# First LayerNorm and in_proj in halves of two chunks, in_wT in two loads, masks ahead of weight copies, later weights loaded behind the next rows

## The chip, the cores and the metric

The kernel runs on the 8 cores of one Trainium2 chip, two dies of four cores. 32 sequences of 512 tokens are shared out, four to a core; every core runs the same program on its own sequences, and no core talks to another. The metric is the device time of the slowest core, in microseconds (us); the time of the kernel before is the median of three runs.

## The reference

```python
h = weight[x] * keep_mask[x]                       # rows of 256
def attn(n):                                       # n = layernorm(h)
    x_and_res = n @ in_proj_w.T                    # 512 columns of u, 256 of res
    u = conv4_causal(u, conv_w) + conv_b           # along the tokens, per channel
    delta = softplus(u @ dt_proj_w.T + dt_proj_b)
    y = scan(state = 0.9 * state + 0.1 * u * sigmoid(delta))
    return y @ out_proj_w.T + res
h = h + attn(layernorm(h))
q = mx_quantize(layernorm(h))                      # fp6 grid, blocks of 32
h = h + q @ mx_quantize(ffn_w).T + ffn_b
```

Everything is float32. A core computes this for four sequences of 512 tokens, so each matrix product has 512 tokens on one side and weights of 256 to 768 columns on the other.

## The kernel before

A sequence is 4 chunks of 128 tokens. The rows are gathered by an indirect DMA for each chunk (GpSimd's queue, L303), multiplied by their keep value on ScalarE (`mask_rows`, L493), normalised, turned by TensorE so that channels lie on the partitions, and from then on a tile is 128 channels by 512 tokens: 4 tiles of u (m = 0 to 3). TensorE's products with float32 accuracy are three products of two parts, hi and lo: ScalarE makes hi (a copy into the fp32r format), VectorE or GpSimd makes lo (the difference), for the activations (nT, u, g) and for the weights (in, dt, ow, ffn). The weights come from DRAM through SyncE's queue and are split once, during the first sequence.

The order of all work is written out by hand, for each engine a list of calls, with semaphores between engines; there is no scheduler. An engine works its list strictly from the top, and a wait holds all that is behind it. The four sequences overlap: while TensorE does dt_proj of one, the next one's rows are gathered, masked and normalised.

The stretch that the change touches is the first sequence and the beginning of the second:

- SyncE loads ids, in_wT whole (768 KB, into the space of g), small, and, behind chunk 1 and chunk 3 of the first rows, dt_wT in quarters; then at once out_wT, ffn_b and ffn_w.
- GpSimd gathers the four first chunks and two of the next sequence, then computes 1/sqrt(var) as a power (`first_inverse_root`, L309), for chunks 0 to 2 and for chunk 3, then in_lo of the second half of in_wT (L396), then gathers on.
- ScalarE makes in_hi (L470, one instruction of 1536 columns), masks, normalises chunk 0 (L509), and makes nT_hi for three chunks and for one (L522). VectorE takes the statistics (L768, L775), normalises chunks 1 to 3 (L783), makes in_lo of the first half (L709) and nT_lo (L790).
- TensorE waits for chunk 1, does nine products of the identity with itself (`WARM_UP`, L1298), turns the chunks (L1035) and does in_proj: tile 0 in two parts of 384 and 128 tokens (L1094, L1097, L1102), tiles 1 to 3 whole (L1126, L1127, L1133). Then dt_proj of the first sequence (L1148, L1149, L1154), with the turning of the second sequence's chunks before its last quarter (L1052), then in_proj of the second sequence, and `out_proj` (L1182, L1183, L1186).
- The convolution of a tile is one first tap on ScalarE (L535, out of PSUM) and three taps on VectorE (L806), each waiting for the one before. Then ScalarE makes u_hi (L542) and GpSimd u_lo (L346). `weight_neighbours` (L724 to L741) on VectorE starts the rounding of ffn_w, before nT_lo of the second sequence (L795).

TensorE's in_proj of the second sequence writes psU, out of which nT_lo has been made:

```python
                if s == 1 and m == 0:

                    pe.wait_ge(nT_lo_ready, 1)
```

After that, and until the last sequence, TensorE's list is long products with other engines' work beside it: merge (L1238) is the last step before the final rounding and the last linear layer.

Of the kernel before, what the change touches and what calls it, by code (L numbers as in the profile page):

```python
# [28 lines left out]
ALU = mybir.AluOpType  # L29
# [3 lines left out]
P = 128  # L33
# [19 lines left out]
def lm_tower_kernel(nc, x, table, in_wT, small, dt_wT, out_wT, ffn_w, ffn_b, out):  # L53
# [14 lines left out]
    with ExitStack() as ctx:  # L68
# [9 lines left out]
        def sems(name, count):  # L78
# [63 lines left out]
        ids_loaded, in_loaded, small_loaded, ow_loaded, bias_loaded, ffn_loaded = (  # L142
            sem(n) for n in ("ids_loaded", "in_loaded", "small_loaded", "ow_loaded", "bias_loaded", "ffn_loaded"))
# [3 lines left out]
        in_hi_ready, in_lo_ready = sem("in_hi_ready"), sems("in_lo_ready", KD)  # L147
# [11 lines left out]
        first_stats, first_aggr, first_var, first_rstd, first_nmr, first_n1, first_turned, first_nT_hi, first_nT_lo = (  # L159
            sem(n) for n in ("first_stats", "first_aggr", "first_var", "first_rstd", "first_nmr", "first_n1",  # L160
                             "first_turned", "first_nT_hi", "first_nT_lo"))
# [37 lines left out]
        def first_part(part):  # L199
            return slice(0, C - 1) if part == 0 else slice(C - 1, C)  # L200
# [50 lines left out]
        def _(sp):  # L251

            sp.dma_start(ids[:], x).then_inc(ids_loaded, 16)
            sp.dma_start(in_stage, in_wT.rearrange("(k p) o -> p k o", p=P)).then_inc(in_loaded, 16)
            sp.dma_start(smalls[:], small).then_inc(small_loaded, 16)
            for half in range(2):

                sp.wait_ge(first_gathered[1 if half == 0 else C - 1], 16)
                for k in range(M)[half_span(half)]:
                    sp.dma_start(dt_stage[:, k, :], dt_wT[k * P:(k + 1) * P]).then_inc(dt_loaded[half], 16)  # L260
            sp.dma_start(ow_stage[:], out_wT.rearrange("(k p) o -> p k o", p=P)).then_inc(ow_loaded, 16)
            sp.dma_start(bias[:], ffn_b.partition_broadcast(P)).then_inc(bias_loaded, 16)
            sp.dma_start(fw, ffn_w.rearrange("(t p) k -> p t k", p=P)).then_inc(ffn_loaded, 16)
# [21 lines left out]
        def _(pool):  # L285
# [20 lines left out]
            def first_inverse_root(part):  # L306
# [68 lines left out]
            def add_bias(s):  # L375
                pool.wait_ge(n2_ready, s + 1)
# [25 lines left out]
            pool.wait_ge(bias_loaded, 16)  # L402
# [4 lines left out]
            dt_proj_lo(2)  # L407
            inverse_root1(1)
# [57 lines left out]
        def _(act):  # L466

            def in_proj_hi():
                act.wait_ge(in_loaded, 16)
                act.activation(in_hi[:], in_stage, ACT.Copy).then_inc(in_hi_ready, 1)  # L470
# [47 lines left out]
            def first_split_nT():  # L518
                for part in range(2):
                    t = first_tokens(part)  # L520
                    act.wait_ge(first_turned, part + 1)
                    act.activation(nT_hi[:, 0, :, t], first_psum(part)[:, :, t], ACT.Copy).then_inc(first_nT_hi, 1)  # L522
# [501 lines left out]
        def _(pe):  # L1024
# [277 lines left out]
            for m in range(1, M):  # L1302
                in_proj(0, m)
# [117 lines left out]
```

## Time and profile before

| | us |
|---|---|
| median of 3 runs (157.61, 157.93, 159.16) | 157.93 |
| the profiled execution | 157.74 |
| its longest span, first to last instruction (core 4) | 155.9 |
| its shortest span (core 1) | 151.3 |
| TensorE busy on core 4 | 142.6 |
| VectorE, GpSimd, ScalarE busy on core 4 | 117.7, 90.8, 82.5 |

Spans are counted on each core from its own first instruction; the rows below give times in that count. A row of a timeline is the start, the length from the first start to the last end, the engine and line, what is written and read with its shape, how many instructions are merged, and in brackets how long the engine had stood idle and what ended that. PE is TensorE, DVE VectorE, ACT ScalarE, POOL GpSimd, SP SyncE. Instructions of one engine overlap by about 0.1 us, TensorE's by more, so a next row can start before the row above has ended.

### The profile page before, as it was taken

The numbers are of one execution on the slowest core, as the hardware profiler recorded it, in microseconds if no ns is written. First come the engines' busy times: TensorE is split into PE (matmuls) and PEld (weight loads), VectorE is DVE, ScalarE is ACT, GpSimd is POOL, SyncE is SP. The second block draws the span as 40 slices with busy tenths as digits, with TensorE's granted clock in tenths as the row PEclk, the third lists the DMA queues.
The fourth block names the chain that finished last, engine by engine and source line by source line (L and its number), as shares of the span: only waits on it lengthen the run. The fifth ranks groups of instructions, "written<-read, shape, count | busy, mean of one in ns | idle before, by whom it ended". The sixth has DMA issues, their size and how long they took to land.

```text
span 155.9 us, 2033 instructions; the slowest of 8 cores (151.3 to 155.9 us)
## 1 busy us (share of the span) xinstructions
PE 142.6 (91%) x708; PEld 118.4 (76%) x708; DVE 117.7 (75%) x200; ACT 82.5 (53%) x157; POOL 90.8 (58%) x102
## 2 busy tenths in 40 slices
PE   0086999999999999999999899999999999999992
PEld 0093977887888898888898789877988888977581
DVE  0068599999899989999999456999991399589312
ACT  3254757588997665599814476534233940054210
POOL 6769949987998816579936236295261660030600
PEclk9999569999999999999999999999999999999659
DMA  3988921003100020000000000003000003000033
GB/s 64 232 196 230 237 55 34 2 0 99 40 4 0 6 65 0 0 0 0 0 4 0 0 0 0 0 4 135 0 0 0 0 6 135 0 0 2 19 122 128
DMA packets 5018, 7.10 MB, mean 46 GB/s; under 512 B 784, under 2 KB 3728, under 8 KB 5008
## 3 DMA queue, kind: packets, MB, share of 16 engines
q1 hardware_dynamic: 4240, 4.87, 10.3%
q0 software_dynamic: 768, 2.11, 6.9%
q8 instruction: 5, 0.08, 0.2%
q14 instruction: 5, 0.04, 0.1%
HBM read 4.88 MB, written 2.10 MB: 45 GB/s over the span
## 4 chain that ended last, share of the span: by engine, by line
PE 74%; DVE 14%; issue 7%; ACT 2%; POOL 1%; DVEq 0%; POOLq 0%
PE psT L1154 4%; PE psZ L1148 4%; PE psZ L1149 4%; PE psT L1148 4%; PE psT L1149 4%; PE psZ L1154 4%; DVE u L806 4%; PE psT L1182 4%; PE psT L1186 4%; PE psT L1183 4%; PE psO L1287 3%; PE psZ L1287 3%; PE psU L1126 3%; PE psU L1133 3%; PE psU L1127 3%
## 5 line engine op out<-in xcount | busy, mean ns | idle before, releaser
L352 POOL TENSOR_TENSOR g_lo<-g,g_hi 128x512 fp32r<-128x512 f32 x16 | 21.0, 1322 | 18.0 <-ACT g_hi L553 17.8
L806 DVE SCALAR_TENSOR_TENSOR u<-psU,smalls,u 128x511 f32<-128x511 f32 (+2 forms) x36 | 25.9, 744 | 3.1 <-ACT u L535 2.5
L346 POOL TENSOR_TENSOR u_lo<-u,u_hi 128x512 fp32r<-128x512 f32 x16 | 21.7, 1367 | 9.4 <-ACT u_hi L542 9.0
L303 POOL DMA_INDIRECT rows<-table,ids x16 | 17.6, 1100 | 4.5 <-issue 3.7
L542 ACT ACTIVATE u_hi<-u 128x512 fp32r<-128x512 f32 x16 | 10.0, 631 | 12.8 <-DVE u L806 12.6
L535 ACT ACTIVATE u<-psU,smalls 128x512 f32<-128x512 f32 x12 | 9.2, 779 | 9.1 <-PE psU L1133 7.7
L1148 PE MATMUL psT<-u_hi,dt_hi 128*128 128x512 f32 x32 | 12.9, 404 | 0.0
L1148 PE MATMUL psZ<-u_hi,dt_hi 128*128 128x512 f32 x32 | 12.8, 402 | 0.0
L1182 PE MATMUL psT<-g_hi,ow_hi 128*128 128x512 f32 x32 | 12.8, 399 | 0.0
L1149 PE MATMUL psZ<-u_hi,dt_lo 128*128 128x512 f32 x32 | 12.7, 396 | 0.0
L1186 PE MATMUL psT<-g_lo,ow_hi 128*128 128x512 f32 x32 | 12.7, 396 | 0.0
L1183 PE MATMUL psT<-g_hi,ow_lo 128*128 128x512 f32 x32 | 12.7, 396 | 0.0
L1149 PE MATMUL psT<-u_hi,dt_lo 128*128 128x512 f32 x32 | 12.7, 396 | 0.0
L1298 PE MATMUL psZ<-ident 128*128 128x128 f32 x18 | 4.1, 424 | 8.2 <-DMA rows<-table,ids 8.2
L1154 PE MATMUL psT<-u_lo,dt_hi 128*128 128x512 f32 x32 | 11.4, 396 | 0.0
L1154 PE MATMUL psZ<-u_lo,dt_hi 128*128 128x512 f32 x32 | 10.7, 396 | 0.0
L553 ACT ACTIVATE g_hi<-g 128x512 fp32r<-128x512 f32 x16 | 9.7, 626 | 1.0 <-DVE g L815 1.0
L1298 PEld LDWEIGHTS psZ<-ident 128*128 128x128 f32 x18 | 3.9, 330 | 8.2 <-issue 8.2
L768 DVE BATCH_NORM_STATS2 stats<-rows 128x6 f32<-128x256 f32 x8 | 3.1, 416 | 9.2 <-issue 9.2
L1202 PE MATMUL psO<-in_hi,nT_hi 128*128 128x256 f32 x32 | 9.5, 297 | 0.0
L1126 PE MATMUL psU<-nT_hi,in_hi 128*128 128x512 f32 x22 | 9.4, 426 | 0.0
L822 DVE TENSOR_TENSOR_SCAN scanned<-decay,psT 128x512 f32<-128x512 f32 x8 | 9.3, 1202 | 0.0
(163 smaller groups left out, 396.1 us busy)
## 6 DMA issues: line engine op xcount, KB each, us to landing
dt_stage<-dt_wT SPq DMA_DIRECT2D x4, 256.0 KB
out<-h SPq DMA_DIRECT2D x2, 512.0 KB, 3.5
g<-in_wT SPq DMA_DIRECT2D x1, 768.0 KB, 5.5
out<-h SPq DMA_DIRECT2D x3, 256.0 KB, 2.3
ow_stage<-out_wT SPq DMA_DIRECT2D x1, 512.0 KB
rows<-table,ids POOLq DMA_INDIRECT x16, 3.6
h<-ffn_w SPq DMA_DIRECT2D x1, 256.0 KB
out<-h SPq DMA_DIRECT2D x2, 128.0 KB, 1.8
```

The lines of the kernel that those rows point to most:

```text
L303: pool.indirect_dma_start(out=rows[:, s, c, :], out_offset=None, in_=table, in_offset=at).then_inc(done, 16)
L346: pool.tensor_tensor(u_lo[:, m, :], u[:, m, :], f32(u_hi[:, m, :]), ALU.subtract).then_inc(u_lo_ready[m], 1)
L352: pool.tensor_tensor(g_lo[:, m, :], g[:, m, :], f32(g_hi[:, m, :]), ALU.subtract).then_inc(g_lo_ready[m], 1)
L542: act.activation(u_hi[:, m, :], u[:, m, :], ACT.Copy).then_inc(u_hi_ready[m], 1)
L806: dve.scalar_tensor_tensor(u[:, m, back:T], u_psum_tile(s, m)[:, 0:T - back], conv_w[:, m, TAPS - 1 - back:TAPS - back], u[:, m, back:T], ...
L1126: pe.matmul(u_psum_tile(s, m), in_hi[:, k, o], nT_hi[:, s % 2, k, :], start=(k == 0), stop=False)
L1148: pe.matmul(z_psum_tile(m), dt_hi[:, k, o], u_hi[:, k, :], start=(k == 0), stop=False)
L1149: pe.matmul(z_psum_tile(m), dt_lo[:, k, o], u_hi[:, k, :], start=False, stop=False)
L1154: ins = pe.matmul(z_psum_tile(m), dt_hi[:, k, m * P:(m + 1) * P], u_lo[:, k, :], start=False, stop=(k == M - 1))
L1182: pe.matmul(psT[:, d, :], ow_hi[:, k, o], g_hi[:, k, :], start=(k == 0), stop=False)
L1183: pe.matmul(psT[:, d, :], ow_lo[:, k, o], g_hi[:, k, :], start=False, stop=False)
L1186: ins = pe.matmul(psT[:, d, :], ow_hi[:, k, o], g_lo[:, k, :], start=False, stop=(k == M - 1))
```

## The change

The first sequence's chunks are now handled two and two (`first_part` returns halves). in_wT comes as two loads with a semaphore each; ScalarE converts the first before the masks and the second between the masks of chunks 1 and 2; both lo parts are VectorE's. VectorE normalises chunks 0 and 2, ScalarE 1 and 3. GpSimd's gathers of the second sequence move behind the first power (two chunks) and behind the second (two chunks). TensorE warms up behind chunk 0, and does in_proj of all four tiles for the first half of the tokens, then for the second.

```diff
-            sp.dma_start(in_stage, in_wT.rearrange("(k p) o -> p k o", p=P)).then_inc(in_loaded, 16)
+            for k in range(KD):
+                sp.dma_start(in_stage[:, k, :], in_wT[k * P:(k + 1) * P]).then_inc(in_loaded[k], 16)
...
+            sp.wait_ge(gathered[1][1], 16 * C // 2)
             sp.dma_start(ow_stage[:], out_wT.rearrange("(k p) o -> p k o", p=P)).then_inc(ow_loaded, 16)
+            sp.dma_start(fw, ffn_w.rearrange("(t p) k -> p t k", p=P)).then_inc(ffn_loaded, 16)
             sp.dma_start(bias[:], ffn_b.partition_broadcast(P)).then_inc(bias_loaded, 16)
-            sp.dma_start(fw, ffn_w.rearrange("(t p) k -> p t k", p=P)).then_inc(ffn_loaded, 16)
...
+            def moments1():
+                pool.wait_ge(aggr1_done, 1)
+                pool.tensor_tensor(ve1[:], mv1[:, :, 1], eps[:], ALU.add).then_inc(var1_ready, 1)
+                pool.tensor_tensor(nm1[:], mv1[:, :, 0], minus_1[:], ALU.mult).then_inc(nm1_ready, 1)
...
             gather(0, range(C))
-            gather(1, range(0, 2))
             pool.wait_ge(const_ready, 7)
             first_inverse_root(0)
+            pool.wait_ge(first_n1, 1)
+            gather(1, range(0, 2))
             first_inverse_root(1)
-            pool.wait_ge(in_hi_ready, 1)
-            pool.tensor_tensor(in_lo[:, 1, :], in_stage[:, 1, :], f32(in_hi[:, 1, :]),
-                               ALU.subtract).then_inc(in_lo_ready[1], 1)
+            pool.wait_ge(first_n1, 2)
             gather(1, range(2, C))
...
-            in_proj_hi()
-            mask_rows(0)
-            act.wait_ge(first_nmr, 1)
-            normalise_chunk(0, 0, n1[:, 0, :], h[:, 0, 0, :]).then_inc(n1_ready, 1)
-            first_split_nT()
-            mask_rows(1, range(0, 2))
+            in_proj_hi(0)
+            mask_rows(0, range(0, 2))
+            in_proj_hi(1)
+            mask_rows(0, range(2, C))
+            first_normalise(0)
+            first_split_nT(0)
+            first_normalise(1)
+            first_split_nT(1)
             dt_proj_hi(0)
             dt_proj_hi(1)
...
             first_tap(0, 0)
+            mask_rows(1, range(0, 2))
             first_tap(0, 1)
+            first_tap(0, 2)
+            split_u(0, 0)
+            first_tap(0, 3)
+            dt_proj_hi(2)
+            split_u(0, 1)
             mask_rows(1, range(2, C))
-            split_u(0, 0)
-            first_tap(0, 2)
-            dt_proj_hi(2)
-            first_tap(0, 3)
-            split_u(0, 1)
...
+            convolve(0, 0, 0, 0)
             statistics1(1, half_span(0), None)
-            convolve(0, 0, 0, 0, 1, 1, 1)
+            convolve(0, 1, 1, 1)
+            convolve(0, 2, 2, 2)
             statistics1(1, half_span(1), bn1_done)
             dve.wait_ge(n1_ready, 1)
-            variance1(span(None), bn1_done, aggr1_done, var1_ready, 1)
-            convolve(0, 2, 2, 2, 3, 3, 3)
+            variance1(span(None), bn1_done, aggr1_done, None, 1)
+            convolve(0, 3, 3, 3)
             weight_neighbours()
...
-            pe.wait_ge(first_gathered[1], 16)
-            for _ in range(WARM_UP):
-                pe.matmul(psZ[:, 0, 0:P], ident[:], ident[:], start=True, stop=True)
-            first_to_channels()
-
-            first_in_proj()
-            for m in range(1, M):
-                in_proj(0, m)
+            pe.wait_ge(first_gathered[0], 16)
+            keep_clock(psZ[:, 0, 0:P], WARM_UP)
+            first_to_channels(0)
+            keep_clock(psZ[:, 0, 0:P], 2)
+            for m in range(M):
+                first_in_proj_hi(0, m)
+            first_to_channels(1)
+            for m in range(M):
+                first_in_proj_lo(0, m)
+            for m in range(M):
+                first_in_proj_hi(1, m)
+                first_in_proj_lo(1, m)
```

`keep_clock(to, count)` is the loop of products of the identity with itself. `first_in_proj_hi(part, m)` is the two hi-hi and two lo-hi products of a tile for 256 tokens, `first_in_proj_lo` the two hi-lo products. `moments1` is called before `inverse_root1(1)` on GpSimd; `variance1` with None leaves out nm and ve.

On GpSimd, from the gathers of the first sequence on, this stood before (rows is the gathered tile, rstd the result of the power, L396 in_lo):

```order
L303 DMA rows<-table,ids 128x257 [waits ids_loaded]
L303 DMA rows<-table,ids 128x257 x5
L309 TENSOR_TENSOR rstd<-ve,neg_half 128x3 [waits first_var,const_ready]
L313 TENSOR_TENSOR nmr<-nm,rstd 128x3 [waits first_rstd]
L309 TENSOR_TENSOR rstd<-ve,neg_half 128x1 [waits first_var]
L396 TENSOR_TENSOR in_lo<-g,in_hi 128x768 [waits in_hi_ready]
L303 DMA rows<-table,ids 128x257 x2
```

and this stands there now:

```order
L307 DMA rows<-table,ids 128x257 [waits ids_loaded]
L307 DMA rows<-table,ids 128x257 x3
L313 TENSOR_TENSOR rstd<-ve,neg_half 128x2 [waits first_var,const_ready]
L315 TENSOR_TENSOR nmr<-nm,rstd 128x2 [waits first_rstd]
L307 DMA rows<-table,ids 128x257 [waits first_n1]
L307 DMA rows<-table,ids 128x257
L313 TENSOR_TENSOR rstd<-ve,neg_half 128x2 [waits first_var]
L315 TENSOR_TENSOR nmr<-nm,rstd 128x2 [waits first_rstd]
```

Two gathers moved from ahead of the first power to between the two powers, behind a wait for VectorE's first normalised chunk, and in_lo is gone.

On VectorE, from the second half's aggregates on, this stood before up to the second tile's convolution (nT_lo of the first sequence, then statistics of the second):

```order
L783 TENSOR_SCALAR n<-rows,mv,rstd 128x256 [waits first_rstd] x3
L709 TENSOR_TENSOR in_lo<-g,in_hi 128x768 [waits in_hi_ready]
L790 TENSOR_TENSOR nT_lo<-psT,nT_hi 128x2x384 [waits first_nT_hi]
L790 TENSOR_TENSOR nT_lo<-psZ,nT_hi 128x2x128 [waits first_nT_hi]
L913 TENSOR_SCALAR gate_b<-smalls 128x4 [waits small_loaded]
L768 BN_STATS stats<-rows 128x6 [waits h_chunk] x2
L806 SCALAR_TENSOR_TENSOR u<-psU,smalls,u 128x511 [waits tap3_done0]
```

and this now:

```order
L801 TENSOR_SCALAR n<-rows,mv,rstd 128x256 [waits first_rstd]
L807 TENSOR_TENSOR nT_lo<-psT,nT_hi 128x2x256 [waits first_nT_hi]
L807 TENSOR_TENSOR nT_lo<-psZ,nT_hi 128x2x256 [waits first_nT_hi]
L932 TENSOR_SCALAR gate_b<-smalls 128x4 [waits small_loaded]
L823 SCALAR_TENSOR_TENSOR u<-psU,smalls,u 128x511 [waits tap3_done0]
L823 SCALAR_TENSOR_TENSOR u<-psU,smalls,u 128x510 [waits tap2_done0]
L823 SCALAR_TENSOR_TENSOR u<-psU,smalls,u 128x509 [waits tap1_done0]
L784 BN_STATS stats<-rows 128x6 [waits h_chunk] x2
```

Both in_lo stand further up now, one normalise is left here, and the two statistics moved from ahead of the first convolution to behind it.

## Rows read from the trace of the kernel before

**Rows 1.** The cores: span and mean granted clock; cores 1 and 4.
```profile
core 1: 151.3 us, clock 1.000
...
core 4: 155.9 us, clock 0.955
```

**Rows 2.** Timeline of TensorE on core 4.
```profile
14.85 0.44 PE L1035 MATMUL psZ<-ident,n 128*128 128x128 f32 x2 [1.36 <-DVE n L783]
...
36.70 0.47 PE L1126 MATMUL psU<-nT_hi,in_hi 128*128 128x512 f32 x1
...
42.40 0.39 PE L1182 MATMUL psT<-g_hi,ow_hi 128*128 128x512 f32 x1
...
134.24 1.95 PE L1238 MATMUL psO<-ident,scanned 128*128 128x128 f32 x16
```

**Rows 3.** Timelines of VectorE, then TensorE, on core 1.
```profile
18.50 4.54 DVE L806 SCALAR_TENSOR_TENSOR u<-psU,smalls,u 128x511 f32<-128x511 f32 x6 [0.72 <-ACT u L535]
...
34.12 1.20 DVE L795 TENSOR_TENSOR nT_lo<-psU,nT_hi 128x1024 fp32r<-128x1024 f32 x1
...
35.47 0.47 PE L1126 MATMUL psU<-nT_hi,in_hi 128*128 128x512 f32 x1 [0.71 <-DVE nT_lo L795]
...
41.16 0.40 PE L1182 MATMUL psT<-g_hi,ow_hi 128*128 128x512 f32 x1
...
132.99 1.95 PE L1238 MATMUL psO<-ident,scanned 128*128 128x128 f32 x16
```

**Rows 4.** Timelines of ScalarE, then TensorE, on core 3.
```profile
23.99 0.91 ACT L493 ACTIVATE rows<-rows 128x256 f32<-128x256 f32 x2 [2.30 <-DMA rows<-table,ids]
...
44.91 0.39 PE L1182 MATMUL psT<-g_hi,ow_hi 128*128 128x512 f32 x1
```

**Rows 5.** Windows of core 4: PE, PEld, DVE, ACT, POOL busy, granted clock, DMA share, GB/s.
```profile
15.00:25.00 10.00, 9.93 (x35) 8.24 (x35) 7.71 (x14) 6.68 (x13) 7.36 (x7) 0.66 0.58 130
145.00:156.00 11.00, 8.16 (x22) 5.50 (x22) 1.97 (x5) 1.45 (x4) 2.48 (x2) 0.67 0.27 95
```

**Rows 6.** Tile view of L783 (ns min/median/max), then timeline of VectorE, on core 4.
```profile
L783 DVE TENSOR_SCALAR n<-rows,mv,rstd x3: 404/410/1886, 12.0 to 12.9; 128x256 f32<-128x256 f32 x3
...
14.71 0.94 DVE L709 TENSOR_TENSOR in_lo<-g,in_hi 128x768 fp32r<-128x768 f32 x1
...
16.85 0.74 DVE L768 BATCH_NORM_STATS2 stats<-rows 128x6 f32<-128x256 f32 x2
19.47 2.32 DVE L806 SCALAR_TENSOR_TENSOR u<-psU,smalls,u 128x511 f32<-128x511 f32 x3 [1.88 <-ACT u L535]
...
25.54 0.33 DVE L778 TENSOR_SCALAR nm<-mv 128x4 f32<-128x4 f32 x1
...
35.35 1.20 DVE L795 TENSOR_TENSOR nT_lo<-psU,nT_hi 128x1024 fp32r<-128x1024 f32 x1
```

**Rows 7.** SyncE's DMA issues on core 4.
```profile
8.09 2.45 SPq L260 DMA_DIRECT2D dt_stage<-dt_wT  x4
```

**Rows 8.** Timeline of ScalarE on core 4.
```profile
9.37 0.91 ACT L493 ACTIVATE rows<-rows 128x256 f32<-128x256 f32 x2 [0.36 <-DMA rows<-table,ids]
12.32 0.60 ACT L509 ACTIVATE n<-rows,nmr,rstd 128x256 f32<-128x256 f32 x1 [2.04 <-POOL nmr L313]
...
18.66 0.78 ACT L535 ACTIVATE u<-psU,smalls 128x512 f32<-128x512 f32 x1 [1.11 <-PE psU L1102]
```

**Rows 9.** Timeline of GpSimd on core 4.
```profile
9.13 0.95 POOL L303 DMA_INDIRECT rows<-table,ids  x1 [0.30 <-issue]
11.12 0.89 POOL L309 TENSOR_TENSOR rstd<-ve,neg_half 128x3 f32<-128x3 f32 x1 [1.04 <-DVE ve L779]
...
12.84 1.79 POOL L396 TENSOR_TENSOR in_lo<-g,in_hi 128x768 fp32r<-128x768 f32 x1
14.81 1.74 POOL L303 DMA_INDIRECT rows<-table,ids  x1 [0.17 <-issue]
```

**Rows 10.** The page's DMA issues: KB each, median us to landing.
```profile
g<-in_wT SPq DMA_DIRECT2D x1, 768.0 KB, 5.5
```

More of the change, by code:

```diff
@@ L199, in first_part @@
         def first_part(part):
[L200 removed]
+            return half_span(part)
         def first_tokens(part):
@@ L516, in normalise1, with first_normalise, first_split_nT @@
                     normalise_chunk(s, c, n1[:, c, :], h[:, s, c, :]).then_inc(n1_ready if c == C - 1 else n1_chunk, 1)
[L518 to L522, printed above, removed]
+            def first_normalise(part):
+                c = first_part(part).stop - 1
+                act.wait_ge(first_nmr, part + 1)
+                normalise_chunk(0, c, n1[:, c, :], h[:, 0, c, :]).then_inc(first_n1_by_act if part == 0 else n1_ready, 1)
+            def first_split_nT(part):
+                t = first_tokens(part)
+                act.wait_ge(first_turned, part + 1)
+                act.activation(nT_hi[:, 0, :, t], first_psum(part)[:, :, t], ACT.Copy).then_inc(first_nT_hi, 1)
             def split_nT(s):
@@ L784, in normalise_first, with first_split_nT @@
                                   ALU.mult).then_inc(first_n1, 1)
-            def first_split_nT():
-                for part in range(2):
-                    t = first_tokens(part)
-                    dve.wait_ge(first_nT_hi, part + 1)
-                    dve.tensor_tensor(nT_lo[:, 0, :, t], first_psum(part)[:, :, t], f32(nT_hi[:, 0, :, t]),
-                                      ALU.subtract).then_inc(first_nT_lo, 1)
+            def first_split_nT(part):
+                t = first_tokens(part)
+                dve.wait_ge(first_nT_hi, part + 1)
+                dve.tensor_tensor(nT_lo[:, 0, :, t], first_psum(part)[:, :, t], f32(nT_hi[:, 0, :, t]),
+                                  ALU.subtract).then_inc(first_nT_lo, 1)
             def split_nT(s):
@@ L1083, in transpose_xd, with first_in_proj_hi, first_in_proj_lo @@
                 ins.then_inc(xd_turned, 1)
[L1086 to L1104 removed]
+            def first_in_proj_hi(part, m):
+                t, o = first_tokens(part), slice(m * P, (m + 1) * P)
+                tile = u_psum_tile(0, m)
+                pe.wait_ge(first_nT_hi, part + 1)
+                for k in range(KD):
+                    pe.matmul(tile[:, t], in_hi[:, k, o], nT_hi[:, 0, k, t], start=(part == 0 and k == 0), stop=False)
+                for k in range(KD):
+                    pe.wait_ge(in_lo_ready[k], 1)
+                    pe.matmul(tile[:, t], in_lo[:, k, o], nT_hi[:, 0, k, t], start=False, stop=False)
+            def first_in_proj_lo(part, m):
+                t, o = first_tokens(part), slice(m * P, (m + 1) * P)
+                pe.wait_ge(first_nT_lo, part + 1)
+                for k in range(KD):
+                    ins = pe.matmul(u_psum_tile(0, m)[:, t], in_hi[:, k, o], nT_lo[:, 0, k, t], start=False,
+                                    stop=(part == 1 and k == KD - 1))
+                if part == 1:
+                    ins.then_inc(u_psum[m], 1)
             def u_bank_free(s, m):
```

94 lines of the change are left out of this document (44 added, 50 removed).

## The prediction

> **What bounds the kernel now.** I read the cores first: spans go from 151.3 us on core 1, which kept the full clock, to 155.9 us on core 4 [rows 1]. The profiled execution took 157.74 us, 1.84 us more than its longest span and within 0.2 us of the median of the timed runs (157.93 us); I sum against 157.74, and add 1.84 us to every span below.
>
> Next TensorE's timeline. On core 4 the second sequence's in_proj begins at 36.70 us, out_proj at 42.40, the last merge at 134.24: 91.84 us from out_proj to merge [rows 2]. On core 1 that stretch is 41.16 to 132.99, 91.83 us [rows 3]; on core 3 it begins at 44.91 [rows 4]. TensorE is busy all through it, so what reaches the end is the start of out_proj, called L below, plus 91.8 us, plus the tail after the merge. The tail is 155.9 - 134.24 = 21.7 us on core 4 and 151.3 - 132.99 = 18.3 us on core 1. The windows say why: core 4 was granted 0.67 of the clock over the last 11 us [rows 5] (three of the eight cores were, 0, 4 and 5; this row stands for them).
>
> What sets L? TensorE may not start the second in_proj before VectorE has emptied psU (nT_lo, L795). On core 4 that ends at 35.35 + 1.20 = 36.55, and in_proj starts 0.15 us later [rows 2, 6]. On core 1 it ends at 35.32; TensorE had stood 0.71 us for it, and out_proj comes 5.84 us after it [rows 3]. So L is the end of nT_lo plus 5.85 us on both, although core 4 ran from 15 to 25 us at 0.66 of the clock [rows 5]. From the first convolution (L806) to that nT_lo VectorE does one instruction after another, for 17.08 us on core 4 (from 19.47) and 16.82 us on core 1 (from 18.50) [rows 3, 6]. VectorE, not TensorE, is the bound from 19 to 36 us. The change is worth (a) how much earlier the first convolution starts and (b) how much longer or shorter this chain becomes.
>
> **The change part by part.** (a) The start, on core 4. Chunk 1 has landed by about 8.05 us, when SyncE issues the dt_wT that waits for it [rows 7]. The mask takes 0.50: 8.6. Before, GpSimd began its power 1.24 us after the third chunk's mask (9.37 + 0.51 = 9.88 to 11.12) [rows 8, 9]; with two chunks I take 1.2: 9.8. The power took 0.89 us for three columns; for two I take 0.76: 10.55, against 12.01 before. VectorE normalises chunk 0 in 0.41 (the median of the three at L783; the longest took 1.89) [rows 6]: 11.0. Here the new order is 1.45 us ahead.
>
> The second half gives much of it back. GpSimd waits for that first normalised chunk and then issues two gathers before the second power. One took 0.95 us [rows 9], with 0.3 us between two. The first meets in_lo of the second weight half, which VectorE starts at about 10.9 and holds for 0.94, to 11.85 [rows 6]. In the rows of before the gather that began beside such an in_lo (at 14.81, in_lo from 14.71 to 15.65) took 1.74 us and ended 0.90 us after VectorE did [rows 6, 9]. By that row the first gather ends at 12.75 and the second at 14.0. (On this pair of engines the Trainium skill, "SBUF — State Buffer", section Who interferes with whom, says that a VectorE instruction with two SBUF inputs contends with a GpSimd instruction that reads SBUF, but it infers that tensor_tensor does not hold up the writing of descriptors. By that the gather would take 0.95 us and the sum would be about 0.6 us lower; the row speaks against it.) I go by the row. Then come the power 0.76 (14.75), nmr 0.2, ScalarE's normalise 0.60 (15.6) [rows 8], two transposes 0.44 and a release (16.1) [rows 2], nT_hi about 0.7 (no more than the 0.78 of the tap for as many columns; 16.8) [rows 8], VectorE's nT_lo about 0.7 (0.94 for 768 columns, here 512; 17.5) [rows 6], two matmuls 0.35, the tap 0.78. The convolution starts at 18.65, against 19.47: 0.8 us earlier. Core 1 has chunk 1 at nearly the same time, so there it is 18.7 against 18.50 [rows 3]: 0.2 us later.
>
> What goes in (a) on every core is GpSimd's in_lo of 1.79 us, beside which the last of VectorE's three normalises took so long that TensorE stood 1.36 us [rows 2, 9]; late in its place is the second power, behind the gathers. The halves of in_wT cost nothing. ScalarE converts the first before a row has landed, the second between chunks 1 and 2, where it idled 0.36 us [rows 8]; the second half's statistics may so come some 0.5 us later, and GpSimd, busy until 14.0, covers it. The first in_lo now falls beside the gather of chunk 2 or 3 and may hold it 0.9 us; chunk 3 is needed only by 12 to 13. Below nothing, above 0.5 us if it lands later than that.
>
> (b) The chain. Two statistics (0.74 us with their overlap) [rows 6] move from before the first convolution to behind it: + 0.72. The operations nm and ve leave for GpSimd: nm took 0.33 us [rows 6]; between nothing and 0.66 for both I choose 0.15, near the lower end, since tiles of four columns are small. From core 1's chain: 16.82 + 0.72 - 0.15 = 17.4 us. GpSimd gets the two operations, after a later statistic: convolutions of tiles 0 to 2 end at 18.65 + 2.3 + 0.75 + 4.5 = 26.2, statistics and aggregates at 27.4, two operations, power, nmr and then u_lo of tile 2 (1.3) at about 30.3, where TensorE would want it at 29.2. It stands 1.1 us; nT_lo ends at 36, later still, and covers that.
>
> Sum. Core 4: 18.65 + 17.4 = 36.05, L = 41.9 against 42.40: 0.5 us earlier. Core 1: L = 41.95 against 41.16: 0.8 us later. Core 3 loses a stall: ScalarE stood 2.30 us for the second pair of rows, with u_hi queued behind it [rows 4]. The change puts that mask behind u_hi of tile 1 and keeps out_wT, ffn_w and bias off the queues until those rows are in; with chunk 1 some 1.1 us later than on core 4, L = 43.0 against 44.91. The spread over these cores closes from 3.75 us to about 1.1.
>
> (c) Weights later. The second pair of rows was in by 23.99 on core 3 [rows 4] and should be by 21 to 23 now; out_wT and ffn_w, 768 KB, follow, and 768 KB of in_wT landed 5.5 us after its issue [rows 10]: 27 to 28.5. VectorE asks for ffn_w after four convolutions at 18.65 + 11 = 29.65. That wait is covered by the convolutions; if the cover goes, VectorE stands at most about 1 us. The other end is nothing.
>
> (d) The clock. TensorE's pieces follow each other more closely, so core 4's drop between 15 and 25 us ((1 - 0.66) x 10 = 3.4 us of TensorE time) [rows 5] may go; VectorE bounds there, so I count nothing beyond (a). If it drops in the new pieces, eight matmuls and the first tile's six come at twice their 0.12 us (half of 5.70 / 24) [rows 2], and the first convolution about 1.3 us later.
>
> The end: the slowest core is one with a long tail. L of 42.1, between core 4's and the latest, + 91.84 + 21.65 = 155.6, + 1.84: I forecast 157.4 us, 0.2% under 157.74. Open are the gathers (-0.6 to +0.5), (c) (0 to +1), (d) (0 to +1.3) and which core draws the long tail (-0.2 to +0.9); the likeliest case lies in 156.4 to 158.6.
>
> **The rivals.** First, the late cores decide and the long tails fall kindly: none, or on early cores alone. Then the latest L counts, with a short tail: 43.1 + 91.84 + 18.4 + 1.84 = 155.2 us. For it: late starts such as core 3's go, and core 1 shows the short tail. Against it: three long tails of eight, in a part that the diff does not touch. Chance 0.20.
>
> Second, VectorE does not hold the gather: 157.4 - 0.6 = 156.8 us. For it, the gather at 9.13 took 0.95 us; against it, the one at 14.81 [rows 9]. This is what the page named above would have. Chance 0.14.
>
> Third, slower: a new hole on TensorE. in_proj ends near 17.9 + 18 x 0.12 = 20.0, and dt_proj waits for the first u_hi until about 21.6. If the clock falls there as it fell on core 4 after the stand of 1.36 us, TensorE loses 3.4 us; the 1.1 us that it stands at u_lo anyway and the 0.7 us that it stands at nT_lo [rows 3] hide part, and 1.6 us reach L: 159.0, and 160 on a late core with a long tail. It decides as soon as the last dt_proj ends after nT_lo. Against it: core 1 stood 0.71 us before its nT_lo and kept the clock [rows 1, 3]. Chance 0.16.
>
> Fourth, the change does not do what it says: the pieces still wait for GpSimd, the clock still drops, and the convolution starts at 19.5 or later: 157.9 us. Chance 0.06.
>
> **How the numbers follow.** Forecast 0.44, then 0.20, 0.14, 0.16, 0.06. A measurement of this kernel can tell about 1% (1.6 us) from no change. Faster by over 1%: nearly all of the first rival, a third of the second, a fifth of the forecast: 0.19 + 0.05 + 0.09 = 0.33. Slower by over 1%: most of the third, a little of the fourth: 0.14. Within: 0.53. The range of 155.2 to 159.2 us leaves out the far ends of the first and third.
>
> **What would show it.** Right: the second in_proj starts 0.15 us after VectorE's nT_lo on every core; the first convolution starts between 18.5 and 20; of the two gathers ahead of the second power one takes about 1.5 us; L lies within 41.5 to 43.2 on all cores. Wrong: gathers of 0.95 us beside in_lo; VectorE waiting for ffn_w; L set by TensorE; a stretch from out_proj to merge that is no longer 91.8 us; no long tail.

## The result: slower, and where the time went

The change took 159.84 us (median of four runs, 159.12 to 160.09), the kernel before 157.77 us in as many runs: a ratio of 1.0108, 95% interval 1.0064 to 1.0153. The forecast was 157.4 us, within 1%, in a range that ended at 159.2. In the table below a median is over all runs unless a number of runs is named, and a ratio compares undisturbed runs alone: it leaves out those in which cores ran at a lower clock throughout, as in three of the six of experiment 5 (168 to 170 us, its profile with two such cores among them), and those more than 1.5% above the fastest of the same kernel.

The profiled execution took 159.64 us. Its cores (span and mean granted clock) answer to [rows 1]:

```profile
core 1: 157.8 us, clock 0.968
...
core 3: 154.3 us, clock 0.989
```

The longest span was 155.9 us before and is 157.8 now, the shortest went from 151.3 to 154.3. VectorE's timeline on core 0, to be held against [rows 6]:

```profile
10.87 0.95 DVE L725 TENSOR_TENSOR in_lo<-g,in_hi 128x768 fp32r<-128x768 f32 x1
...
16.79 0.69 DVE L807 TENSOR_TENSOR nT_lo<-psZ,nT_hi 128x512 fp32r<-128x512 f32 x1 [1.02 <-ACT nT_hi L535]
17.40 2.93 DVE L932 TENSOR_SCALAR gate_b<-smalls 128x4 f32<-128x4 f32 x1
21.23 2.31 DVE L823 SCALAR_TENSOR_TENSOR u<-psU,smalls,u 128x511 f32<-128x511 f32 x3 [0.90 <-ACT u L548]
...
37.09 1.21 DVE L812 TENSOR_TENSOR nT_lo<-psU,nT_hi 128x1024 fp32r<-128x1024 f32 x1
```

GpSimd's timeline on core 0, to be held against [rows 9]:

```profile
11.23 1.47 POOL L307 DMA_INDIRECT rows<-table,ids  x1 [0.45 <-DVE n L801]
13.01 0.95 POOL L307 DMA_INDIRECT rows<-table,ids  x1 [0.30 <-issue]
13.99 0.73 POOL L313 TENSOR_TENSOR rstd<-ve,neg_half 128x2 f32<-128x2 f32 x1
...
16.78 0.95 POOL L307 DMA_INDIRECT rows<-table,ids  x1 [0.30 <-issue]
17.76 2.53 POOL L319 TENSOR_TENSOR dt_lo<-dt_stage,dt_hi 128x512 fp32r<-128x512 f32 x2
```

and ScalarE's, to be held against [rows 8]:

```profile
15.03 0.60 ACT L518 ACTIVATE n<-rows,nmr,rstd 128x256 f32<-128x256 f32 x1 [1.70 <-POOL nmr L315]
16.16 0.60 ACT L535 ACTIVATE nT_hi<-psZ 128x512 fp32r<-128x512 f32 x1 [0.53 <-PE psZ L1061]
...
20.42 0.78 ACT L548 ACTIVATE u<-psU,smalls 128x512 f32<-128x512 f32 x1 [2.62 <-DVE gate_b L932]
```

The place is gate_b (L932), four columns that VectorE computes between the last nT_lo and the first convolution. It took 0.15 us before and takes 2.93 here. It begins at 17.40 beside a gather on GpSimd (until 17.73); GpSimd's dt_lo begins at 17.76, two of them back to back until 20.29; gate_b ends at 20.33. The first tap (ScalarE's part of the convolution) waits for gate_b (2.62 us, ScalarE's last row), and the convolution begins at 21.23, where 18.65 was forecast. On seven of the eight cores gate_b took 2.80 to 2.94 us. Core 7 shows that dt_lo alone holds it too: there GpSimd stood for ScalarE's dt_hi, no gather was running, and gate_b came 0.03 us behind the start of dt_lo. VectorE's row, then GpSimd's:

```profile
19.20 1.27 DVE L932 TENSOR_SCALAR gate_b<-smalls 128x4 f32<-128x4 f32 x1
...
19.17 2.53 POOL L319 TENSOR_TENSOR dt_lo<-dt_stage,dt_hi 128x512 fp32r<-128x512 f32 x2 [0.72 <-ACT dt_hi L483]
```

It was let in after the first of the two dt_lo, at 20.47.

From there all goes as in the kernel before. TensorE on core 0, to be held against [rows 2]:

```profile
17.54 0.50 PE L1126 MATMUL psU<-nT_lo,in_hi 128*128 128x256 f32 x2
...
24.35 0.61 PE L1173 MATMUL psZ<-u_hi,dt_hi 128*128 128x512 f32 x1 [4.20 <-ACT u_hi L555]
...
38.44 0.47 PE L1151 MATMUL psU<-nT_hi,in_hi 128*128 128x512 f32 x1 [0.20 <-DVE nT_lo L812]
...
44.13 0.39 PE L1207 MATMUL psT<-g_hi,ow_hi 128*128 128x512 f32 x1
...
136.00 1.95 PE L1263 MATMUL psO<-ident,scanned 128*128 128x128 f32 x16
```

The second in_proj starts 0.14 us after nT_lo (37.09 + 1.21 = 38.30), out_proj 5.83 us after it, the last merge 91.87 us after that. So 2.3 of the 2.6 us reach the end (the chain from the convolution to nT_lo took 17.06 us instead of the forecast 17.4): core 1's out_proj starts at 44.26, its tail is a long one (113.5 us from out_proj to the end of the span), and 44.26 + 113.5 + 1.84 = 159.6 us.

Windows of core 4 (columns as in [rows 5]) show the clock:

```profile
15.00:20.00 5.00, 4.98 (x39) 4.39 (x37) 3.98 (x4) 2.24 (x4) 4.22 (x5) 1.00 0.26 67
25.00:30.00 5.00, 5.00 (x13) 3.98 (x12) 4.79 (x12) 3.03 (x6) 4.19 (x5) 0.50 0.39 52
```

In the new pieces of in_proj it is full on all eight cores (1.00 in 15 to 20 us; core 4 had 0.66 over 15 to 25 before [rows 5]). It falls later, behind the 4.05 to 4.21 us for which TensorE stands until the first u_hi on seven cores: 0.50 to 0.71 there in 25 to 30 us (0.50, on cores 4 and 6, is the lower of its two levels, 1.2 of 2.4 GHz). On cores 2, 4 and 6 this makes TensorE late too (nT_lo waits up to 0.46 us for nT_hi); on the others VectorE still ends last.

### The profile page after: what moved, and what is told of

The parts are those of the page before. It is cut to its first block, busy times and chain, and to the rows that moved or that the text cites. A ratio compares the mean times of both kernels' runs of the same rounds, so it can differ in the third digit from the quotient of the medians.

```text
span 157.8 us, 2082 instructions; the slowest of 8 cores (154.3 to 157.8 us)
## 1 busy us (share of the span) xinstructions
PE 141.4 (90%) x730; PEld 118.0 (75%) x730; DVE 119.3 (76%) x198; ACT 83.1 (53%) x159; POOL 89.3 (57%) x104
## 4 chain that ended last, share of the span: by engine, by line
PE 62%; DVE 23%; DMA 4%; ACT 4%; issue 3%; POOL 2%; DVEq 0%; ACTq 0%
DVE u L823 10%; PE psT L1207 4%; PE psT L1208 4%; PE psT L1211 4%; PE psZ L1312 3%; PE psT L1173 3%; PE psZ L1173 3%; PE psZ L1174 3%; PE psT L1174 3%; PE psT L1179 3%; PE psZ L1179 3%; PE psO L1312 3%; DMA rows<-table,ids 3%; PE psU L1151 2%; PE psU L1158 2%
## 5 line engine op out<-in xcount | busy, mean ns | idle before, releaser
L1173 PE MATMUL psT<-u_hi,dt_hi 128*128 128x512 f32 x32 | 13.4, 419 | 0.0
L1173 PEld LDWEIGHTS psZ<-u_hi,dt_hi 128*128 128x128 f32 x32 | 6.1, 190 | 5.7 <-issue 4.3
L518 ACT ACTIVATE n<-rows,nmr,rstd 128x256 f32<-128x256 f32 x14 | 7.4, 590 | 4.0 <-POOL nmr L348 2.3
```

The source lines that it names most:

```text
L1173: pe.matmul(z_psum_tile(m), dt_hi[:, k, o], u_hi[:, k, :], start=(k == 0), stop=False)
```

## The experiments

"L" is the start of out_proj on a core, as in the prediction. The rest of a span was 110 to 111 us, or 111.3 to 113.5 where the clock fell in the tail ("long").

| run | L, mean (first to last core) | long tails | median us | kernel before beside it | ratio (interval) |
|---|---|---|---|---|---|
| before | 42.89 (41.16 to 44.91) | 3 | 157.77 | | |
| the change | 44.49 (43.87 to 45.24) | 3 | 159.84 | 157.77 | 1.0108 (1.0064 to 1.0153) |
| 1 gate_b early | 42.55 (42.04 to 42.90) | 4 | 158.42 | 158.55 | 1.0021 (0.9953 to 1.0090) |
| 2 dt_lo waits | 42.36 (42.16 to 42.65) | 2 | 158.18 | 158.55 | 1.0038 (0.9969 to 1.0106) |
| 3 tap does not wait | 43.89 (43.41 to 44.51) | 2 | 159.20 | 158.55 | 0.9919 (0.9815 to 1.0022) |
| 4 before, gate_b late | 46.14 (43.19 to 47.19) | 2 | 162.57 | 158.55 | 1.0239 (1.0145 to 1.0333) |
| 5 = 1, bias over 128 | 42.64 (42.31 to 42.87; six cores) | 0 of six | 155.13 (three runs) | 159.30 | 0.9748 (0.9663 to 0.9833) |
| 12 (and 6) before, bias over 128 | 42.79 (41.78 to 44.32) | 0 | 156.19 | 158.44 | 0.9978 (0.9903 to 1.0052) |
| 7 change, bias over 128 | 44.58 (42.85 to 45.46) | 0 | 157.59 | 159.30 | 0.9964 (0.9894 to 1.0034) |
| 8 = 1, weights at once | 44.03 (41.88 to 46.30) | 5 | 158.26 (one run) | 159.30 | |
| 9 = 1, a reduce in its place | 42.90 (42.17 to 43.55) | 5 | 158.46 (one run) | 158.73 (one run) | |
| 10 = 1, gathers behind | 42.63 (41.82 to 44.33) | 4 | 159.61 (one run) | 158.73 (one run) | |
| 11 = 1, nm and ve on VectorE | 43.11 (42.17 to 43.65) | 5 | 159.15, 160.59 | 158.73 (one run) | |

L and the long tails are those of one profiled execution of each kernel; experiments 8 to 11 are read from them and not from their times. The theory was that gate_b's collision with dt_lo is the loss. The rival was TensorE's long stand and its clock.

**1. gate_b early.**

```diff
                 if part == 0:
+                    dve.wait_ge(small_loaded, 16)
+                    dve.tensor_scalar(gate_b[:], dt_b, 0.5, -0.5 * math.log(2.0), ALU.mult, ALU.add).then_inc(gate_b_ready, 1)
                     normalise_first(0, 1)
...
-            dve.wait_ge(small_loaded, 16)
-            dve.tensor_scalar(gate_b[:], dt_b, 0.5, -0.5 * math.log(2.0), ALU.mult, ALU.add).then_inc(gate_b_ready, 1)
```

> Theory (collision): in the changed kernel gate_b starts on VectorE at 17.40 us on core 0 and ends at 20.33, 0.04 us after the second of GpSimd's two dt_lo; the first tap waits 2.62 us for it. Moved ahead of the first normalised chunk, where VectorE stands 0.92 us, gate_b takes 0.15 to 0.3, the tap starts when in_proj's first tile is done (about 18.1) and the first convolution at 18.9 to 19.3 on all cores instead of 20.97 to 21.75; the start of out_proj moves by the same 2.1 to 2.5 us to 41.5 to 43, and the time to 157.2 to 158.0. Rival (TensorE's stand and clock): the time was lost by the 4.2 us that TensorE stands before dt_proj and the clock of 0.5 to 0.7 behind it; then gate_b's place moves the convolution but out_proj stays at 43.5 or later and the time above 159.

VectorE on core 1:

```profile
9.52 0.16 DVE L926 TENSOR_SCALAR gate_b<-smalls 128x4 f32<-128x4 f32 x1
...
17.00 0.69 DVE L807 TENSOR_TENSOR nT_lo<-psZ,nT_hi 128x512 fp32r<-128x512 f32 x1 [1.27 <-ACT nT_hi L535]
19.19 2.32 DVE L823 SCALAR_TENSOR_TENSOR u<-psU,smalls,u 128x511 f32<-128x511 f32 x3 [1.50 <-ACT u L548]
...
35.03 1.21 DVE L812 TENSOR_TENSOR nT_lo<-psU,nT_hi 128x1024 fp32r<-128x1024 f32 x1
```

gate_b takes 0.16, the convolution starts at 19.11 to 19.99 over the cores (up to 0.7 us later than expected), and L is 1.9 us earlier in the mean, on every core within 42.04 to 42.90. The collision theory holds for L, and the rival of TensorE's clock falls. The time is 0.4 us above what was expected: that of the kernel before, not less.

**2. The same by a wait added on GpSimd.** gate_b stays where the change put it.

```diff
+            pool.wait_ge(gate_b_ready, 1)
             dt_proj_lo(0)
             dt_proj_lo(1)
```

> gate_b stays where the change has it; GpSimd waits for it before its first dt_lo, so a wait is added and nothing is moved. Theory (collision): gate_b then ends some 0.1 us after the gather that ends at 17.73, at 17.8 to 17.9 instead of 20.33; dt_lo starts 0.1 to 0.2 us later than 17.76; the first convolution starts at 18.9 to 19.3, and the time is 157.2 to 158.0, as with gate_b moved. Rival (gate_b is slow for a reason of its own, as a late small or ScalarE's work): it still takes over 2 us, dt_lo and all behind it on GpSimd come later, and the time is 160 to 162.

VectorE, then GpSimd, on core 0:

```profile
18.00 0.30 DVE L933 TENSOR_SCALAR gate_b<-smalls 128x4 f32<-128x4 f32 x1
...
17.36 0.95 POOL L307 DMA_INDIRECT rows<-table,ids  x1 [0.30 <-issue]
18.39 2.53 POOL L319 TENSOR_TENSOR dt_lo<-dt_stage,dt_hi 128x512 fp32r<-128x512 f32 x2
```

gate_b ends with the gather (17.36 + 0.95 = 18.31) and takes 0.20 to 0.32 us over the cores. So the gather held it first, and dt_lo, ready by then, went ahead of it. One added wait, which puts dt_lo off by less than 0.1 us, gives back 2.1 us of L, as much as moving gate_b. The convolution starts at 19.25 to 19.75 over the cores and the time is 158.18, both up to 0.5 us above what was expected.

**3. The tap does not wait.**

```diff
             act.wait_ge(small_loaded, 16)
-            act.wait_ge(gate_b_ready, 1)
...
+            act.wait_ge(gate_b_ready, 1)
             tanh(0, 0)
```

> Only ScalarE's wait for gate_b moves, from ahead of the first tap to ahead of the first tanh, which alone reads it. Theory (collision): gate_b still ends at 20.33; the tap now runs at about 18.1 to 18.9, but the convolution stands behind gate_b in VectorE's list and starts at 20.4 instead of 21.23, so 0.8 to 0.9 us come back: time 158.8 to 159.2. If only the wait of the tap mattered, the convolution would start at 18.9 and the time be 157.2 to 158.0; if gate_b were no cause, nothing would move and the time be 159.8.

VectorE, then ScalarE, on core 4:

```profile
17.67 2.94 DVE L932 TENSOR_SCALAR gate_b<-smalls 128x4 f32<-128x4 f32 x1
20.52 2.30 DVE L823 SCALAR_TENSOR_TENSOR u<-psU,smalls,u 128x511 f32<-128x511 f32 x3
...
18.41 0.78 ACT L548 ACTIVATE u<-psU,smalls 128x512 f32<-128x512 f32 x1 [0.35 <-PE psU L1126]
```

The tap runs at 18.41, the convolution still only behind gate_b. From the last nT_lo to the convolution it takes 2.72 to 2.78 us, and 3.61 to 3.75 on the seven cores in the change: 1.0 us of the loss was the tap's wait (0.8 to 0.9 were expected), and the rest is VectorE's own list. L comes only 0.6 us earlier in the mean, as core 7 of the change had lost less (2.09 us from nT_lo to the convolution) and the rows came later in this execution. Its time is no measure: the interval of the ratio holds no change and a gain of 1.8%.

**4. The collision put into the kernel before.**

```diff
-            dve.wait_ge(small_loaded, 16)
-            dve.tensor_scalar(gate_b[:], dt_b, 0.5, -0.5 * math.log(2.0), ALU.mult, ALU.add).then_inc(gate_b_ready, 1)
             statistics1(1, half_span(0), None)
+            dve.wait_ge(small_loaded, 16)
+            dve.tensor_scalar(gate_b[:], dt_b, 0.5, -0.5 * math.log(2.0), ALU.mult, ALU.add).then_inc(gate_b_ready, 1)
```

> The kernel before, with gate_b alone moved behind the two statistics that follow it, some 0.7 us later: on core 4 from 16.78 to about 17.5, where the gather of 16.86 to 17.82 is on GpSimd and dt_lo follows at 17.84. Theory (collision): gate_b takes 2.5 to 2.9 us instead of 0.15 on most cores, the first convolution starts at 21.2 instead of 19.47 on core 4 and 1.2 to 2.5 us later on the others, and the time is 1.0 to 2.3 us longer than before: 158.8 to 160.1. Rival: gate_b takes 0.15 to 0.3 there too, and the time is that of before within 0.5 us (157.3 to 158.3).

VectorE, then GpSimd, on core 4:

```profile
18.59 2.95 DVE L915 TENSOR_SCALAR gate_b<-smalls 128x4 f32<-128x4 f32 x1
22.45 4.54 DVE L806 SCALAR_TENSOR_TENSOR u<-psU,smalls,u 128x511 f32<-128x511 f32 x6 [0.90 <-ACT u L535]
...
28.17 2.41 DVE L778 TENSOR_SCALAR nm<-mv 128x4 f32<-128x4 f32 x1
...
18.01 0.96 POOL L303 DMA_INDIRECT rows<-table,ids  x1 [0.30 <-issue]
19.00 2.51 POOL L317 TENSOR_TENSOR dt_lo<-dt_stage,dt_hi 128x512 fp32r<-128x512 f32 x2
```

On seven cores gate_b takes 2.91 to 2.97 us. On core 3 it began as late as on the others (0.34 us before the end of the gather, there 0.33 to 0.38), yet it ended with the gather, took 0.33, and L was 43.19 there; why is not shown. The direction was right, the size was not: 4.0 us for an expected 1.0 to 2.3. L came 3.2 us later in the mean, 2.0 of it at the first convolution, as expected, and 1.2 in the chain behind it, which the expectation left as it was. The third row belongs to that chain. Put off so far, nm, another tensor_scalar of four columns, meets GpSimd and takes 2.38 to 2.41 us on the seven cores (0.33 on core 4 before [rows 6], 0.17 to 1.00 over the cores).

**5 to 7 and 12. The tail.** The bias products of the last stretch, one partition of weights, spread over 128; nothing else.

```diff
-        ones = sb("ones", [1, P])
+        ones = sb("ones", [P, P])
...
-            pool.memset(ones[:], 1.0).then_inc(const_ready, 1)
+            pool.memset(ones[:], 1.0 / P).then_inc(const_ready, 1)
...
-                    pe.matmul(to, ones[:], bias[0:1, :], start=(c == first), stop=False)
+                    pe.matmul(to, ones[:], bias[:], start=(c == first), stop=False)
```

Into the kernel of experiment 1:

> The kernel with gate_b early, and the bias products of the last stretch (L1300: before each fall of the clock in the tail these had run, with one partition of weights) spread over 128 partitions, 1/128 of the bias from each. Theory (the draw of the tail hides the rest): a core's span is the start of out_proj plus 110.2 us, or plus 113.4 where the clock falls in the tail (three of eight cores in this kernel's profile, at 0.6 to 0.7 of the clock); if the products of one partition are what brings the fall, all eight tails are 110 to 110.6 us, the spans 152.2 to 153.4 and the time 154.5 to 155.3. Rival (the fall is brought by the short stands between the last pieces, not by these products): two to four of eight tails stay at 113.4 and the time at 157.5 to 158.5.

Into the kernel before, twice, and into the change:

> The kernel before with the same bias products over 128 partitions and nothing else. By the theory all tails are 110 to 110.6 us and the slowest core is the one whose out_proj starts last, 43.5 to 44.9 us: time 155.5 to 157.0, some 1 us or more above the kernel with gate_b early and the same tail. If the fall stays, the time stays at 157.5 to 158.5.

> The changed kernel with the same bias products over 128 partitions and nothing else. By the theory all tails are 110 to 110.6 us; out_proj starts at 43.9 to 45.2 us, so the time is 156.2 to 157.3, some 2 us above the kernel with gate_b early and the same tail, and within 0.8 us of the kernel before with it. If the fall stays, the time stays at 159 to 160.

> The kernel before with the bias products over 128 partitions once more, for a number of its own: one undisturbed run gave 156.64 us, with out_proj starting between 42.1 and 44.9 us. Theory (with the tail's draw gone the change's worth shows, as the latest out_proj: 44.9 before, 43.9 to 45.5 with the change, 42 to 43 with gate_b early): 156.0 to 157.2, so 1 to 2 us above the 155.13 of gate_b early with the same tail, and 0.4 to 1.6 below the 157.59 of the change with it. Rival (early or late out_proj makes no difference once the tail is mended): 154.8 to 155.5.

TensorE's last stretch on core 0, a long tail, in the change, and a window of it (columns as in [rows 5]):

```profile
138.75 1.99 PE L1300 MATMUL psZ<-bias,ones 1*128 1x256 f32 x8
140.67 3.72 PE L1312 MATMUL psZ<-ffn_T,xT 128*128 128x256 f32 x16
...
149.71 1.91 PE L1312 MATMUL psO<-ffn_T,xT 128*128 128x256 f32 x4
...
150.00:155.00 5.00, 4.92 (x14) 3.57 (x13) 1.15 (x3) 0.72 (x2) 0.00 (x0) 0.58 0.37 133
```

and on core 0 of experiment 7:

```profile
137.36 1.89 PE L1300 MATMUL psZ<-bias,ones 128*128 128x256 f32 x8
139.09 3.62 PE L1312 MATMUL psZ<-ffn_T,xT 128*128 128x256 f32 x16
...
146.31 1.03 PE L1312 MATMUL psO<-ffn_T,xT 128*128 128x256 f32 x4
...
140.00:148.00 8.00, 7.74 (x40) 6.58 (x39) 6.00 (x18) 3.94 (x9) 2.74 (x4) 1.00 0.01 3
```

The products take the same time each (1.99 and 1.89 us for eight), but behind them the last linear's four take 1.03 us instead of 1.91, as the granted clock is 1.00 there (140 to 148 us) and not 0.58 (150 to 155 us). Over the ten kernels with the old products 35 of 80 cores had a long tail (the table); with the new ones none of 30. (What in the products does it was not tried.) With the draw gone, the order is what the latest L says: the change 157.59, before 156.19, the change with gate_b early 155.13 (154.95 to 155.21). Experiment 6 has the same order on the chip of 5 and 7: 156.64 and 156.91, and two runs at 168. Experiment 7 came 0.3 us above its expected range and up to 1.4 us above the kernel before, where at most 0.8 was expected, and its gate_b again took 2.7 to 2.9 us on six cores. The interval for 12 holds no change, although its median lies 2.3 us under the one beside it; for the kernel before, that ratio keeps only the four shortest of 17 runs, so those with few long tails.

**8. The weights at once.** Experiment 1 without the wait ahead of out_wT, ffn_w and bias.

```diff
-            sp.wait_ge(gathered[1][1], 16 * C // 2)
```

> The kernel with gate_b early, without the wait that holds out_wT, ffn_w and bias back until the second pair of rows is in (they are issued behind dt_wT, as before). Theory (late rows): 768 KB more stand ahead of those rows, so ScalarE waits 1 to 2.5 us for them on some cores, and out_proj starts 1 to 2 us later on those, at 43.5 to 45, with the spread over the cores back at 2 to 3 us. Rival (the mask's new place behind u_hi alone is what closed the spread): out_proj starts at 42 to 43 on all cores as with the wait.

ScalarE on core 0:

```profile
22.95 0.91 ACT L501 ACTIVATE rows<-rows 128x256 f32<-128x256 f32 x2 [3.00 <-DMA rows<-table,ids]
```

The spread of L is back, at 4.4 us, more than expected: the change has put the mask of the first pair of the next rows between the first and the second tap, and here it waits 3.00 us for them with three taps behind it. So in this execution the delayed weights are what keeps the spread small; without them the new place of the mask costs.

**9. Another form in gate_b's place.** Experiment 1 with a reduce there that nothing reads.

```diff
+            dve.tensor_reduce(probe[:], dt_b, AX.X, ALU.max)
             convolve(0, 0, 0, 0)
```

> The kernel with gate_b early, and where gate_b stood (behind the last nT_lo, ahead of the first convolution, at 17.4 to 18 us, beside the gather and dt_lo on GpSimd) a tensor_reduce of the same 128x4 input into a column that nothing reads; the tap does not wait for it. Theory A (only forms that need the ports that VectorE shares with GpSimd are held): the reduce has one input and ends after 0.1 to 0.3 us; convolution and out_proj stay as with gate_b early (18.9 to 20.0, 42 to 43). Theory B (any small VectorE instruction with both operands in SBUF is held by dt_lo): the reduce takes 2.5 to 2.9 us and the convolution starts at 20.1 to 21.2 on most cores.

VectorE, then GpSimd, on core 0:

```profile
18.40 0.15 DVE L934 TENSOR_REDUCE probe<-smalls 128x1 f32<-128x4 f32 x1
...
17.79 0.95 POOL L308 DMA_INDIRECT rows<-table,ids  x1 [0.30 <-issue]
```

and on core 3, where GpSimd had stood for dt_hi:

```profile
19.09 0.15 DVE L934 TENSOR_REDUCE probe<-smalls 128x1 f32<-128x4 f32 x1
...
19.05 2.54 POOL L320 TENSOR_TENSOR dt_lo<-dt_stage,dt_hi 128x512 fp32r<-128x512 f32 x2 [0.70 <-ACT dt_hi L484]
```

It takes 0.15 us on all eight cores, on seven of them beside the gather. On core 0 it begins 0.34 us before the gather ends; gate_b, begun 0.33 us before the end of its gather in the change, took 2.93. On core 3 it begins 0.04 us behind the start of dt_lo; gate_b, 0.03 us behind it on core 7 of the change, took 1.27. So theory A holds, beside dt_lo on a single core: with the same four columns read, it is the form of the instruction that counts and not its size. The Trainium skill, "SBUF — State Buffer", section Who interferes with whom, has VectorE's tensor_scalar among the forms that can take the pair of ports that it shares with GpSimd, and tensor_reduce not. The trace agrees, with 2.93 and 1.27 against 0.15 us.

**10. The gathers behind the second power.**

```diff
-            pool.wait_ge(first_n1, 1)
-            gather(1, range(0, 2))
             first_inverse_root(1)
+            pool.wait_ge(first_n1, 1)
+            gather(1, range(0, 2))
             pool.wait_ge(first_n1, 2)
```

> The kernel with gate_b early and GpSimd's two gathers of the second sequence moved from ahead of the second power to behind it. Prediction's step (the gathers put the second half off): the second power starts at 13.05 instead of 13.95, and the first convolution comes 0.8 to 0.9 us earlier against the landing of chunk 1, out_proj at 41.2 to 42.1. Rival (TensorE, not GpSimd, is what the second half waits for: its list holds the second half's transposes behind part one's products until 15.74): the power comes 0.9 us earlier but the convolution only 0 to 0.3 us, and out_proj stays at 41.8 to 42.9.

GpSimd, then VectorE, on core 1:

```profile
14.03 0.70 POOL L313 TENSOR_TENSOR rstd<-ve,neg_half 128x2 f32<-128x2 f32 x1 [2.33 <-DVE ve L797]
...
19.07 2.32 DVE L823 SCALAR_TENSOR_TENSOR u<-psU,smalls,u 128x511 f32<-128x511 f32 x3 [1.49 <-issue]
...
30.45 0.95 DVE L743 TENSOR_SCALAR bscale<-amax 128x16 f32<-128x16 f32 x1
...
35.66 1.21 DVE L812 TENSOR_TENSOR nT_lo<-psU,nT_hi 128x1024 fp32r<-128x1024 f32 x1
```

Here the second power starts right behind its ve (13.79), and the convolution 5.28 us after that ve; in experiment 1 it took 6.07 to 6.26 over the cores. Four more cores gained 0.1 to 0.6 us, cores 0 and 6 lost up to 0.3, and core 7, whose clock fell to 0.77 to 0.80 in 12 to 20 us, lost 1.2. And the chain behind grew, on core 1 to 17.80 us (19.07 to 36.87) from 17.05; bscale alone takes 0.95 instead of 0.21. In the mean L stays where it was. Neither expectation holds in full: the gathers did put the second half off, but with them behind the power L gained nothing in the mean.

**11. nm and ve back on VectorE.**

```diff
-            variance1(span(None), bn1_done, aggr1_done, None, 1)
+            variance1(span(None), bn1_done, aggr1_done, var1_ready, 1)
...
-            moments1()
```

> The kernel with gate_b early and the second sequence's nm and ve back on VectorE, as in the kernel before. From the first convolution to the end of nT_lo the chain was 17.05 us with them on GpSimd. By the prediction's choice (0.15 for both) it becomes 17.2; by the upper end (0.33 each) 17.4 to 17.7; out_proj moves by the same 0.15 to 0.65. Rival (the moment they leave, GpSimd's u_lo comes later and gives it back): out_proj stays or comes earlier.

VectorE on core 0:

```profile
20.24 2.32 DVE L820 SCALAR_TENSOR_TENSOR u<-psU,smalls,u 128x511 f32<-128x511 f32 x3 [1.50 <-ACT u L545]
...
28.83 0.17 DVE L793 TENSOR_SCALAR nm<-mv 128x4 f32<-128x4 f32 x1
...
31.92 1.09 DVE L740 TENSOR_SCALAR bscale<-amax 128x16 f32<-128x16 f32 x1
...
36.43 1.21 DVE L809 TENSOR_TENSOR nT_lo<-psU,nT_hi 128x1024 fp32r<-128x1024 f32 x1
```

From the convolution to the end of nT_lo it is 17.40 us (20.24 to 37.64; 17.38 to 17.40 on all cores), against 17.07: 0.33 us. The two make 0.27 of it, nearer the upper end than the 0.15 that the prediction chose: from the start of the third convolution to that of the fourth it is 3.63 to 3.64 us on all cores, and 3.37 without them. They run for 0.15 (28.83 to 28.98), and nm starts only when the aggregates have ended. The rounding behind is regrouped by what now meets GpSimd and what no longer does (bscale 1.09 us instead of 0.23, the step behind it 1.70 instead of 1.45, the first cast 0.43 instead of 1.40) and takes as long as before within 0.03 us.

## Why the prediction missed

**The step that failed** is the last of the part on the start: "two matmuls 0.35, the tap 0.78. The convolution starts at 18.65". Between that nT_lo and the convolution VectorE's list holds gate_b, for which the tap waits; it stood in the rows of the order, and the sum had no term for it. Nor had a rival. In the kernel before, core 4's gate_b (16.78 to 16.93) had begun between two gathers, the one over at 14.81 + 1.74 = 16.55 [rows 9] and the next begun at 16.86; in the change it comes 0.6 us after the start of the last gather ahead of dt_lo. For the stretch from that nT_lo to the convolution the sum had 1.15 us; it took 3.61 to 3.75 on seven cores, and 1.49 to 1.51 on all eight with gate_b early. Experiments 1, 2 and 4 show the collision from three sides. It is the miss in its size too: the forecast was built on L = 42.1 on the slowest core, and L came at 44.26.

**What stood, up to that step.** On core 0 the sum's times came out one by one: first gather to 12.70 (12.75 forecast), second to 13.96 (14.0), power to 14.72 (14.75), ScalarE's normalise to 15.63 (15.6), nT_hi to 16.76 (16.8), nT_lo to 17.48 (17.5). The first gather beside in_lo took 1.47 to 1.48 us on all eight cores, the second 0.95. So the rival of a gather of 0.95 us falls. (The Trainium skill, "SBUF — State Buffer", section Who interferes with whom, infers that tensor_tensor leaves the writing of descriptors alone. Here it does not: beside in_lo the gather takes 0.5 us more on every core, and in experiment 10, where it begins long after in_lo, 1.02 to 1.03 us; the measurement decides.) And a smaller hole: from nT_lo to the convolution experiment 1 needs 1.50 us on core 1 (17.69 to 19.19), and the sum had 1.15. One of the sums is off: in (d), 14 products at 0.12 us more are 1.7 us and not 1.3; with the clock full in these pieces nothing hung on it.

**The chain.** Forecast 17.4, measured 17.07. The term that was mis-sized most is the two operations that left: 0.27 us for both (experiment 11), not 0.15. The rest is small: the statistics added 0.66 us and not 0.72, and the rounding took 0.1 less than on core 1 before.

**The spread over the cores** was to close from 3.75 us to about 1.1: 1.37 in the change, 0.86 with gate_b early, and experiment 8 shows the delayed weights behind it. VectorE did not wait for ffn_w.

**The frame** (L, 91.8 us, tail) held, and the slowest core had a long tail, as forecast. But the tail weighed more than the prediction made of it: with 35 long tails in 80, some core mostly draws one, and a later or earlier L of one core hardly shows. This is why experiment 1, with the latest L 2.0 us earlier than before, measures the same as before; with the draw gone the two are 155.13 and 156.19 us.

**The third rival** named a slower end at 159.0 to 160, and the time came there by another road. Its stand of TensorE was real, longer than it said (4.2 us for 1.6) because the convolution was late, and the clock did fall behind it; but that cost L 0.3 to 0.7 us, on three cores. In experiment 1 the stand is 1.9 us, and VectorE covers what the clock then loses.

## What to carry to other kernels

Go through every instruction that stands between the last step of a sum and the next, however small: a four-column one that takes 0.15 us can take 2.9 if a long one on the other engine is ready when it is. Put such constants where both engines stand idle, or let the long one wait for the short one. And where the slowest of eight cores is the metric, first look for a draw such as the tail's: until it is gone it can hide a gain such as the 1.1 us (156.19 to 155.13) here in a part before it.

## What was not expected of the hardware

gate_b was ready first (17.40 us against 17.76 for dt_lo) and yet was served last. Where it began during the last gather ahead of dt_lo, and dt_lo followed at once (0.02 to 0.03 us), it waited for both dt_lo too on 28 of 29 cores: seven in the change, eight in experiment 3, seven of eight in 4, six in 7. Where it began within 0.05 us of the start of the first dt_lo it waited only for that one (core 7 of the change, cores 0 and 6 of experiment 7: 1.27 to 1.35 us), although the second followed without a gap. Where dt_lo was made to wait (experiment 2) it ended with the gather on all eight cores. What decides between these is not shown.

The clock's fall in the tail hung on the bias products ahead of it: as many of them, each as long, brought no long tail on any of 30 cores once they were spread over 128 partitions (35 of 80 before).
